# Quantising by threshold jumps: five fixed jumps and a loop of single ones in place of six and a loop of pairs

### What does this kernel compute?

```python
cb = codebook / max(abs(codebook))              # 32 codes, in no order
normalized = (weight + lora_delta) / scale      # 512x512, scale by group of 128
thresholds = (cb[:-1] + cb[1:]) * 0.5
idx = searchsorted(thresholds, normalized, side='left')   # binary search of 5 levels
w_eff = cb[idx] * scale + lora_delta
x = x + ffn0(x @ w_eff.T)                       # ffn0: 4-bit weights, one product, bias
c = x @ W.T + b + 2 * lora(x)                   # layer 1, adapters by slot
x = x + (silu(c @ Wg.T) * (c @ Wu.T)) @ Wd.T
```

### What does the change do?

Five jumps are unrolled in place of six. The loop takes one jump a pass and max(count - 5, 1) passes, read straight from `njump`. The mask places are laid out anew, with one place for the loop's low masks and one for its high masks, and the loop has one pair of diagonals in place of two. GpSimd writes the diagonals of jumps 3 and 4 (3 and 5 before). The matmul on idle data ahead of the jumps stays and now counts a semaphore too. On VectorE some steps behind the loop trade places, and ScalarE makes all four high parts of layer 1's weight after the x copies, where two stood right behind the first coded tiles.

```diff
@@ -52,10 +51,12 @@
 
-FIXED = 6
+FIXED = 5
 LOW, HIGH = slice(0, 2), slice(2, 4)
-RING_LOW = ((0, LOW), (1, LOW), (0, HIGH), (1, HIGH), (0, LOW), (1, LOW))
-RING_HIGH = ((0, LOW), (0, HIGH), (1, LOW), (1, HIGH), (0, HIGH), (1, LOW))
+RING_LOW = ((0, LOW), (1, LOW), (0, HIGH), (1, HIGH), (0, LOW))
+MORE_LOW, MORE_HIGH = (1, LOW), (0, HIGH)
+RING_HIGH = ((1, HIGH), (0, LOW), (1, LOW), (0, HIGH), (1, HIGH))
+MORE_MAX = CODES - 1 - FIXED
 
 def build_program(nc, a, out):
@@ -93,9 +94,8 @@
         jump_hi = sb("jump_hi", [P, CODES], F32R)
         jump_lo = sb("jump_lo", [P, CODES], F32)
         njump = sb("njump", [P, 1], I32)
-        npairs = sb("npairs", [P, 1], I32)
         diag_fixed = sb("diag_fixed", [P, FIXED, 2, P], F32R)
-        diag = sb("diag", [P, 2, 2, P], F32R)
+        diag = sb("diag", [P, 2, P], F32R)
         slog = sb("slog", [P, KT * CG], F32)
         scale = sb("scale", [P, KT * CG], F32)
         rscale = sb("rscale", [P, KT * CG], F32)
@@ -246,8 +246,8 @@
             fixed_part(3, 0, jump, CODES + 3)
             pool.wait_ge(s["jump_lo_made"], 1)
             fixed_part(3, 1, jump_lo, 3)
-            fixed_part(5, 0, jump, CODES + 5)
-            fixed_part(5, 1, jump_lo, 5)
+            fixed_part(4, 0, jump, CODES + 4)
+            fixed_part(4, 1, jump_lo, 4)
 
             pool.wait_ge(slots_in, 16)
             for b in range(B // 2, B):
@@ -276,16 +276,16 @@
             act.wait_ge(slog_in, 16)
             act.activation(scale[:, :], slog[:, :], ACT.Exp).then_inc(s["scale_made"], 1)
 
-            def diagonal_part(i, col, parity):
+            def diagonal_part(i, col):
 
                 src, at = (jump, col + CODES) if i == 0 else (jump_lo, col)
-                act.activation(diag[:, parity, i, :], con[:, C_ID:C_ID + P], ACT.Copy,
+                act.activation(diag[:, i, :], con[:, C_ID:C_ID + P], ACT.Copy,
                                scale=src[:, bass.ds(at, 1)]).then_inc(s["diag_made"], 1)
 
-            def diagonal(e, col, parity):
-                act.wait_ge(s["high_used"], e - 5)
-                diagonal_part(0, col, parity)
-                diagonal_part(1, col, parity)
+            def diagonal(e):
+                act.wait_ge(s["high_used"], e - 3)
+                diagonal_part(0, e)
+                diagonal_part(1, e)
 
             def fixed_part(e, i, src, col):
 
@@ -323,16 +323,15 @@
             first_part(0, jump, CODES)
             act.wait_ge(s["jump_lo_made"], 1)
             first_part(1, jump_lo, 0)
-            for e in (1, 2, 4):
+            for e in (1, 2):
                 fixed_part(e, 0, jump, CODES + e)
                 fixed_part(e, 1, jump_lo, e)
             by_scale(2)
             by_scale(3)
-            act.wait_ge(s["pairs_made"], 2)
-            more = act.value_load(npairs[0:1, 0:1], min_val=1, max_val=CODES // 2 - 3)
+            act.wait_ge(s["more_made"], 1)
+            more = act.value_load(njump[0:1, 0:1], min_val=1, max_val=MORE_MAX)
             with act.Fori(0, more) as j:
-                diagonal(2 * j + 6, 2 * j + 6, 0)
-                diagonal(2 * j + 7, 2 * j + 7, 1)
+                diagonal(j + FIXED)
             for t in range(KT):
                 lora_scaled(t)
 
@@ -344,9 +343,9 @@
             def coded(t):
 
                 if t < 2:
-                    act.wait_ge(s["low_used"], 2 * more + 6)
+                    act.wait_ge(s["more_low"], more + 1)
                 else:
-                    act.wait_ge(s["high_used"], 2 * more + 8)
+                    act.wait_ge(s["high_used"], more + (2 + FIXED))
                 for g in range(CG):
                     at, col = slice(g * P, (g + 1) * P), slice(t * CG + g, t * CG + g + 1)
                     ins = act.activation(w01[:, t, at], acc[t][:, at], ACT.Identity, bias=base0[:, col],
@@ -370,11 +369,9 @@
             act.wait_ge(s["base_made"], 1)
             coded(0)
             coded(1)
-            act.wait_ge(w1_in, 16)
-            w1_high(0)
-            w1_high(1)
+            w2t_high(1)
+            act.wait_ge(s["high_used"], more + 4)
             w01_high(1)
-            w2t_high(1)
             coded(2)
             w2t_high(2)
             w01_high(2)
@@ -390,8 +387,9 @@
                 act.activation(wc_hi[:, k, :], wc[k][:, :], ACT.Copy, scale=2.0 / 15.0).then_inc(s["wc_hi_made"], 1)
             for k in range(KT):
                 x_high(1, k)
-            w1_high(2)
-            w1_high(3)
+            act.wait_ge(w1_in, 16)
+            for k in range(KT):
+                w1_high(k)
             for k in range(KT):
                 if k == 0:
                     act.wait_ge(ad_in, 16 * (B // 2))
@@ -587,7 +585,7 @@
             dve.tensor_scalar(place[:, CODES:2 * CODES], iota, rank[:, 0:1], step_c[:, 0:1], ALU.is_equal,
                               ALU.mult).then_inc(s["place_made"], 1)
             after(count_made)
-            dve.tensor_scalar(njump[:, :], peak[:, :], -5.0, 2.0, ALU.add, ALU.max).then_inc(s["pairs_made"], 1)
+            dve.tensor_scalar(njump[:, :], peak[:, :], -float(FIXED), 1.0, ALU.add, ALU.max).then_inc(s["more_made"], 1)
 
             def add_lora(t):
 
@@ -616,23 +614,29 @@
             def compare_high(e):
 
                 parity, place_of = RING_HIGH[e]
-                if e in (0, 2):
-                    dve.wait_ge(s["low_used"], 2 * more + (5 + e // 2))
-                elif e in (1, 3):
-                    dve.wait_ge(s["high_used"], 2 * more + (1 + e // 2))
+                if e == 0:
+                    dve.wait_ge(s["low_used"], 4)
+                elif e == 1:
+                    dve.wait_ge(s["low_used"], 5)
+                elif e == 2:
+                    dve.wait_ge(s["more_low"], more + 1)
                 else:
-                    dve.wait_ge(s["high_used"], 2 * more + e)
+                    dve.wait_ge(s["high_used"], more + (e - 1))
                 dve.tensor_scalar(above[:, parity, place_of, :], q[:, HIGH, :], jump[:, e:e + 1], None, ALU.is_gt
                                   ).then_inc(s["above_high"], 1)
 
-            def compare(e, col, parity):
-
-                dve.wait_ge(s["low_used"], e - 1)
-                dve.tensor_scalar(above[:, parity, LOW, :], q[:, LOW, :], jump[:, bass.ds(col, 1)], None,
+            def compare_more(e):
+
+                parity, place_of = MORE_LOW
+                dve.wait_ge(s["low_used"], 2)
+                dve.wait_ge(s["more_low"], e - 4)
+                dve.tensor_scalar(above[:, parity, place_of, :], q[:, LOW, :], jump[:, bass.ds(e, 1)], None,
                                   ALU.is_gt).then_inc(s["above_low"], 1)
-                dve.wait_ge(s["high_used"], e - 5)
+                parity, place_of = MORE_HIGH
+                dve.wait_ge(s["low_used"], 3)
+                dve.wait_ge(s["high_used"], e - 3)
                 dve.wait_ge(s["q_made"], 3)
-                dve.tensor_scalar(above[:, parity, HIGH, :], q[:, HIGH, :], jump[:, bass.ds(col, 1)], None,
+                dve.tensor_scalar(above[:, parity, place_of, :], q[:, HIGH, :], jump[:, bass.ds(e, 1)], None,
                                   ALU.is_gt).then_inc(s["above_high"], 1)
 
             def scaled(t):
@@ -643,8 +647,6 @@
                     tile, tile, rscale[:, t * CG:(t + 1) * CG].unsqueeze(2).to_broadcast([P, CG, P]), ALU.mult))
 
             add_lora(0)
-            dve.wait_ge(s["pairs_made"], 1)
-            dve.tensor_scalar(npairs[:, :], njump[:, :], 1, None, ALU.logical_shift_right).then_inc(s["pairs_made"], 1)
             add_lora(1)
             dve.wait_ge(s["rscale_made"], 1)
             second_scaled = scaled(1)
@@ -668,19 +670,17 @@
             dve.wait_ge(s["jump_read"], 2)
             compare_low(0)
             compare_low(1)
-            dve.wait_ge(s["pairs_made"], 2)
-            more = dve.value_load(npairs[0:1, 0:1], min_val=1, max_val=CODES // 2 - 3)
+            dve.wait_ge(s["more_made"], 1)
+            more = dve.value_load(njump[0:1, 0:1], min_val=1, max_val=MORE_MAX)
             add_lora(2)
             compare_low(2)
+            add_lora(3)
             compare_low(3)
-            add_lora(3)
             compare_low(4)
-            compare_low(5)
             after(code0_made)
             dve.tensor_scalar(base0[:, :], scale[:, :], code0[:, 0:1], None, ALU.mult).then_inc(s["base_made"], 1)
             with dve.Fori(0, more) as j:
-                compare(2 * j + 6, 2 * j + 6, 0)
-                compare(2 * j + 7, 2 * j + 7, 1)
+                compare_more(j + FIXED)
 
             def w01_low(t):
 
@@ -703,26 +703,25 @@
             compare_high(0)
             dve.wait_ge(q4_in, 16)
             levels(0)
+            compare_high(1)
+            compare_high(2)
             dve.wait_ge(s2_in, 32)
             dve.wait_ge(s["levels"], 1)
             dequantised(0)
-            compare_high(1)
-            compare_high(2)
             compare_high(3)
+            compare_high(4)
             with_lora(0)
```

(51 more changed lines are left out.)

### What did one profiled run look like?

How to read it: one execution, slowest core, us unless ns; L and a number is a source line. 1 busy time by engine, 2 the same in 40 slices (tenths; PEclk the granted TensorE clock), 3 DMA queues, 4 the chain that set the end, 5 groups by cost and what they waited for, 6 DMA issues and landing times.

```text
span 249.0 us, 3436 instructions
## 1 busy us (share of the span) xinstructions
PE 243.8 (98%) x1122; PEld 198.8 (80%) x1122; DVE 116.1 (47%) x226; ACT 110.7 (44%) x214; POOL 21.3 (9%) x31
## 2 busy tenths in 40 slices
PE   7899999999999999999999999999999999999995
PEld 3477688888889888888888888888888888888894
DVE  4999989996322223233322223334422333222255
ACT  2784889652222515334433533443443344344230
POOL 1456464000000000000000000000000000000000
PEclk9999999999999999999999999999999999999999
DMA  5996239970000000000000000000400000000005
GB/s 172 277 333 211 62 65 388 394 254 0 0 3 0 0 0 0 0 3 1 0 0 0 0 0 0 0 0 0 168 4 0 0 0 0 0 0 0 0 0 168
DMA packets 10863, 15.58 MB, mean 63 GB/s; under 512 B 3620, under 2 KB 6692, under 8 KB 10852
## 3 DMA queue, kind: packets, MB, share of 16 engines
q1 hardware_dynamic: 9732, 13.77, 17.2%
q0 software_dynamic: 832, 1.57, 1.8%
q10 hardware_dynamic: 288, 0.11, 0.2%
HBM read 13.35 MB, written 2.10 MB: 62 GB/s over the span
## 4 chain that ended last, share of the span: by engine, by line
PE 95%; DVE 2%; ACT 1%; issue 0%; DVEq 0%; ACTq 0%
PE bank L1030 20%; PE bank L1029 20%; PE bank L1073 9%; PE bank L1075 9%; PE bank L953 9%; PE bank L954 8%; PE bank L955 8%; PE bank L918 4%; PE bank L926 2%; PE bank L970 1%; PE bank L1061 1%; PE bank L1063 1%; PE bank L1045 1%; PE bank L1044 1%; PE bank L878 1%
## 5 line engine op out<-in xcount | busy, mean ns | idle before, releaser
L1030 PE MATMUL bank<-c_lo,gu_w 128*128 128x512 f32 x216 | 84.0, 389 | 0.0
L1029 PE MATMUL bank<-c_hi,gu_w 128*128 128x512 f32 x216 | 84.0, 389 | 0.0
L821 DVE TENSOR_TENSOR h<-gact,bank 128x512 f32<-128x512 f32 x27 | 18.6, 688 | 85.4 <-PE bank L1030 84.5
L1030 PEld LDWEIGHTS bank<-c_lo,gu_w 128*128 128x128 f32 x216 | 40.6, 188 | 8.4
L1029 PEld LDWEIGHTS bank<-c_hi,gu_w 128*128 128x128 f32 x216 | 40.5, 188 | 8.4
L1073 PE MATMUL bank<-h_hi,d_w 128*128 128x512 f32 x104 | 40.5, 389 | 0.0
L1075 PE MATMUL bank<-h_lo,d_w 128*128 128x512 f32 x104 | 40.5, 389 | 0.0
L476 ACT ACTIVATE gact<-bank 128x512 f32<-128x512 f32 x27 | 16.2, 598 | 43.1 <-PE bank L1030 43.1
L482 ACT ACTIVATE h_hi<-h 128x512 fp32r<-128x512 f32 x27 | 17.1, 632 | 40.8 <-DVE h L821 40.8
L825 DVE TENSOR_TENSOR h_lo<-h,h_hi 128x512 fp32r<-128x512 f32 x27 | 18.7, 692 | 9.8 <-ACT h_hi L482 9.8
L1075 PEld LDWEIGHTS bank<-h_lo,d_w 128*128 128x128 f32 x104 | 19.5, 188 | 4.1
(11 more groups left out here) (148 smaller groups left out, 324.2 us busy)
## 6 DMA issues: line engine op xcount, KB each, us to landing
x<-in_x SPq DMA_DIRECT2D x4, 512.0 KB, 12.8
wg_raw<-in_wg SPq DMA_DIRECT2D x1, 1792.0 KB, 9.2
wu_raw<-in_wu SPq DMA_DIRECT2D x1, 1792.0 KB, 14.3
wd_raw<-in_wd SPq DMA_DIRECT2D x1, 1792.0 KB, 18.4
out_t<-x SPq DMA_DIRECT2D x7, 256.0 KB, 2.3
w<-in_w SPq DMA_DIRECT2D x4, 256.0 KB, 4.1
w_raw<-in_w SPq DMA_DIRECT2D x1, 1024.0 KB, 16.4
q<-in_q SPq DMA_DIRECT2D x1, 512.0 KB, 6.7
```

Source lines behind the costliest of these rows:

```text
L821: dve.tensor_tensor(h[:, parity, :], gact[:, parity, :], bank[2 * parity + 1][:, :], ALU.mult).then_inc(s["h_made"], 1)
L1029: pe.matmul(bank[2 * parity + part][:, :], w, c_hi[:, k, tok], start=(k == 0), stop=False)
L1030: mm = pe.matmul(bank[2 * parity + part][:, :], w, c_lo[:, k, tok], start=False, stop=(k == KT - 1))
```

### How long did it take before?

| | |
|---|---|
| time, median of three | 250.8 us |
| profiled execution, its own time | 250.74 us |
| its span in the profile | 249.0 us |
| TensorE busy | 243.8 us (98%) |
| VectorE busy | 116.1 us (47%) |
| ScalarE busy | 110.7 us (44%) |
| GpSimd busy | 21.3 us (9%) |
| TensorE in the chain that ended last | 95% |
| granted TensorE clock | 1.00 |
| VectorE busy from 20 to 25 us | 4.96 of 5.00 us |

### What was expected?

TensorE was taken to bound the stage, its jump matmuls almost without a gap. 16 matmuls fewer give 3.8 us, a removed VectorE wait 0.1 to 0.3 more: 250.8 - 3.9 = 246.9 us, range 246.1 to 248.6.

### What happened to the run time?

Run time went down by 1.6%.

| | before | after |
|---|---|---|
| time, median | 250.82 us (4 runs) | 246.86 us (4 runs, 246.85 to 247.17) |
| ratio, 95% interval | | 0.9837 (0.9822 to 0.9851) |
| span of the profiled execution | 249.0 us | 245.2 us |
| TensorE busy | 243.8 us | 239.9 us |
| VectorE busy | 116.1 us | 113.4 us |

The kernel is 4.0 us faster, where 3.9 was forecast. The granted TensorE clock was 1.00 in both profiles from 4 to 36 us.

What follows compares the result with a forecast made beforehand.

Steps and rivals of the forecast that it cites:

- The number of jumps: Codebook's jumps: at most eight, about five likeliest; with six or fewer the loop runs once, leaving out 16 matmuls.
- with eight jumps: Strongest way to slower: loop runs three times, nothing left out, TensorE stalls twice, 252.6 us; slower overall had 0.09.
- The stall per pass: Loop's one pair of diagonals, rewritten only after last use: 0.39 us each, about 0.9 with the handover.
- The 249.8 us named for seven jumps: Codebook with seven jumps: one stall on the loop's diagonals eats half the gain, about 249.8 us.
- The size of the step: TensorE's jump stage: 16 matmuls fewer on the chain at 0.24 us a matmul, 3.8 us.
- the removed wait for a mask place: VectorE's 0.62 us wait ahead of the loop goes and may give back 0.1 to 0.3 us more.
- The room of the followers: VectorE loses some 3.3 us of work and wait, and keeps about 1.5 us before TensorE uses its first low half.
- the margin of before: Old kernel: VectorE's first low half, begun at 26.50, took 0.68, some 2 us before TensorE came to use it.
- the late place of ScalarE's copies of layer 1's weight: ScalarE gets rid of four diagonals and moves the layer-1 copies back; no size given.
- Further down: ScalarE's last adapter copy still waits for a transfer at 46.59; sums need about 6 us, TensorE wants them near 55.

Runs made afterwards that it cites:

- the second run of the new kernel: The new kernel unchanged, run again beside the new kernel with eight jumps on the same chip: 247.54 us, ratio 0.9861.

### Why was the prediction right?

The prediction was 246.9 us, from 250.8; measured were 246.86 against 250.82. The main cause is that two jumps of zero step, 16 matmuls, are no longer made on TensorE, the engine that bounds the kernel, and that the masks come fast enough for it to collect all of that. From the first jump matmul to the product behind the jumps it took 15.38 us before and 11.48 after, 3.9 us less, and from the first high part (the first matmul behind it on weights split into a high and a low part) to the end it took 219.8 and 219.9 us. With the minimum of loop passes raised so that the new kernel adds eight jumps again, it took 253.0 us and the gain was gone.

**The number of jumps.** The codebook's number of jumps was not in the profile; it was argued from the algorithm that about five thresholds are reachable, so that six jumps would do. The new loop made one pass of 8 matmuls, so there are at most six. This was the real risk of the forecast, and that it came out so is in part luck: the trace of before fits any number of jumps up to eight, and the codebook is drawn at random. The forecast said that with eight jumps the time would be 252.6 us; with the loop made to run three passes the new kernel took 253.0 us. The stall per pass was put at 0.9 us. The profile shows 0.96 us of idle time, and by the starts of the passes it cost 1.1 to 1.2 us, because the one pair of diagonals is rewritten only after its last use. For a codebook of eight jumps the change would be a loss. The 249.8 us named for seven jumps was not tried.

**The size of the step.** 3.8 us for 16 matmuls, from the pace of the old loop (3.79 us for 16), and 0.1 for a wait that goes: measured 3.89. The pace of the stage held: 15.38 / 64 and 11.48 / 48 are both 0.24 us a matmul. The split is not exact: without a wait 8 matmuls took 1.83 us, so 16 are 3.7 us, and 0.2 us are small waits that went.

**What the matmuls bring by themselves.** Here the forecast was right in its sum but didn't see what carried it. It took the 3.8 us as the matmuls' own, and the removed wait for a mask place as worth 0.1 to 0.3 us. With the loop taken out of the old kernel, and nothing else, the jumps took 12.74 us: 15.38 - 12.74 = 2.6 us of the 3.9, and the kernel 248.6 us. Late copies changed nothing there that can be told (12.67 us), and the high compares moved forward as well brought 0.3 us (12.37). The last 0.9 us, to the 11.48 of the new kernel, are its new mask places and the rest of its order together, which no run separates. In the old places VectorE stands idle for 0.54 us until one is free and is one compare behind; in the old order a step of 0.68 us on the coded weight stands ahead of the last two high compares; both make TensorE wait for the masks of the high halves. So the feeders' waits, small beside eight jumps, would have cost 1.3 us beside six, of which the places are at most about 0.7 us, an estimate from one compare of 0.66 us.

**The room of the followers.** VectorE's low parts were forecast to be ready about 1.5 us before TensorE's first high part, and 0.47 was left. The step mis-sized was the margin of before: it was read from the first low part of the coded weight, done 2.0 us early, while the low part of the 4-bit weight, two steps further, was done only 0.8 us early. It was enough. What kept it enough was the late place of ScalarE's copies of layer 1's weight, which the forecast named in half a sentence: with the first two back in their early place in the new kernel ScalarE waited 3.23 us for the layer-1 weight, and TensorE's first high part came 0.96 us later.

**Further down.** As forecast, the transfers of layer 1's adapters don't move with the jumps (ScalarE's last adapter copy began at 45.99 us, 0.6 earlier), and it did no harm: VectorE's last step that layer 1's first matmul needs was done 2.8 us before TensorE asked for it. The gain reached the end whole.

### What carries over to other kernels?

A loop's least number of passes is work too: look in the timeline at how often it ran, and ask what the data need. When work is taken off the bounding engine, read the margin of every input of what follows, the last to be ready and not the first found, since the feeders (here VectorE and ScalarE) must now deliver the same parts in less time; here 1.3 of 3.9 us hung on mask places and order. A single buffer cost nothing here while the loop made one pass, and a stall of 1.1 to 1.2 us in each further one. The Trainium skill, "Perfetto Trace Analysis", section "Optimization Strategy", says that consistent bubbles, the same gap repeating on the engine that should be saturated, can mean a lack of buffers for the next tile. The new kernel with its loop made to run three passes agrees: the same gap of 0.96 us twice, while the one pair of diagonals was rewritten. A second pair was not tried in it.

### What did the runs show of the hardware?

The start of the jumps moved between profiled executions, from 10.77 to 11.94 us, though no edit touches the first transfer or the first matmuls on it. This LoRA transfer of 256 KB took 3.6 us to land in the kernel before and 4.8 us in three of the runs, and the matmuls on it began at 5.47 and at 6.21 to 6.24 us; also with the transfer landed in 3.8 us, the first four took 2.61 in place of 1.88 us in the second run of the new kernel, which wasn't looked into. That is up to 1.2 us of the span, more than most of the parts told apart here, so kernels of different runs were compared from the start of the jumps and not by their times.
